# Copying the key tiles to the four row groups in a decoder layer: SBUF-to-SBUF transfers in place of selection products and PSUM copies

## The chip, the cores and the metric

The kernel runs on the 8 NeuronCores of one Trainium2 chip. Each core computes one of the 8 batch entries of a decoder layer and holds all weights itself; the cores exchange nothing. The metric is the device time in microseconds (us) of the slowest core. The kernel before the change took 254.27 us (median of 3 runs, 254.15 to 255.12).

## The reference, cut to what matters

```python
# per core: x [256, 1024], ctx [256, 1024]; 32 query heads, 8 key/value heads, head size 32
x = x + attn(layernorm(x), Wq, Wk, Wv, Wo)              # causal, rotary embedding on q and k
x = x + xattn(layernorm(x), ctx, Wq, bq, Wk, bk, Wv, bv, Wo, bo)   # no mask, no rotation
x = x + fp8_linear(layernorm(x), weight, weight_scale)  # 128-wide blocks quantised to fp8

# both attentions: 4 query heads share one key/value head
scores = einsum('kgqd,kmd->kgqm', q, k) / sqrt(32)
out = softmax(scores) @ v
```

A matrix product in float32 precision is made of three passes over rounded halves: high x high, low x high, high x low.

## The kernel before, in words

**Tiles and units.** All activations stand transposed: a projected tile is [128 features, 256 tokens]. The queries of an attention are eight such tiles, Q0.0 to Q0.7 (Q1.0 to Q1.7 in the second attention). One tile holds four query heads, on partitions 0-31, 32-63, 64-95, 96-127 (the four row groups), and makes a *unit* u of the attention; its four heads share key head u. The keys are two tiles of four key heads each, K0.0 and K0.1 (K1.0, K1.1). A projected tile lies in a PSUM bank, goes (in the first attention) through the rotation on VectorE (`tile_rotate`), and is then split into a high half by ScalarE (`tile_high`, semaphore `hi_ready`) and a low half by VectorE (`tile_low`, `lo_ready`) in one of four SBUF buffers `part0` to `part3`, used in turn by all 20 tiles in the order `TILE_NAMES`.

**Why keys are copied.** The scores of a unit are four matmuls of 32 rows that run on the four row groups, so key head u must stand on every row group. `keys` is [128, 8 heads, 2 halves, 256 tokens]. In the kernel before, TensorE makes the copies: `copied_keys` (L926 to L935) multiplies the split key tile by `pick`, a 0/1 matrix that GpSimd writes at the start, so that one 128x512 matmul puts one key head on all four row groups in one of the head banks 0 to 3; ScalarE copies two of the four results to `keys` and VectorE the other two (`copy_keys`, L324; its instructions stand under L502 and L330 in the profile). `KEYS_AT` puts the four groups of products into slots 6 and 10 of the first attention and slots 0 and 3 of the second. The first `maxima` of an attention waits for `keys_act` and `keys_dve`.

**Order of work.** Each attention is a written-out timeline of slots, the same loop on TensorE, ScalarE and VectorE; in each slot TensorE makes one eighth of a query projection (three 128x256 matmuls), and the steps of the units are placed by their offsets in `TIMES`, eight slots from unit to unit: `maxima` (scores for the row maxima, slot 13 or 12), the maxima turned (15), `scores` (23), exponentials on ScalarE (25), values and sums (30 or 29). A query tile's halves are made at slots 9 and 10 (8 and 9). `maxima` of unit 0 thus reads the keys at slot 13 in the first attention and slot 12 in the second. Unit 4 is the first to need K0.1 or K1.1, at slot 45 or 44.

**Buffers of the tiles.** `part_free` (L315) lets a tile into its buffer only when the tile four before it is read: for a key tile that was the last of its four products. Q0.2 and Q0.3 (and Q1.2, Q1.3) follow key tiles.

**Weights.** 44 chunks of 512 KB are loaded by SyncE (SP) in `LOAD_ORDER`, by `load_up_to` (L371), into a ring of 11 places and five places of other tensors. Before each load, SP waits until the place's chunk before it is used up. ScalarE makes the high half of a chunk (`split_hi`, L357, L502), at slots given by `HI_AT`, and GpSimd the low half (`split_lo`, L363) in the same order. All of SP's transfers go through one queue, which feeds all 16 DMA engines in order. O0.0 is the 13th chunk; its load waits for the end of K0.1, that of O0.1 for the end of Q0.0. The load of Q1.7 waits for the end of K1.0, that of O1.0 for the end of K1.1, that of O1.1 for the start of V1.1 at slot 15.

**Start.** GpSimd writes the constants one by one (`step`, L417), `pick` among them (L432); TensorE waits for all 12 of them, then runs 62 warm-up matmuls before the transposed x.

Of the kernel before, what the change touches and what calls it, by code (L numbers as in the profile page):

```python
# [58 lines left out]
for _name in CHUNK_NAMES:  # L59
    if _name[0] == "F" and int(_name[2:]) in F_PLACE:  # L60
        PLACE.append(F_PLACE[int(_name[2:])])
    else:
# [18 lines left out]
HEAD_BANKS, OUT_BANKS, WARM_BANK = (0, 1, 2, 3), (6, 7), 6  # L81
USE_BANK = ([(f"x{i}", i) for i in range(2 * TT)]
            + [("rows", 4), ("K0.0", 4), ("K0.1", 5), ("V0.0", 6), ("V0.1", 7)]
            + [(f"K0.{i} {g}", g) for i in range(K_CHUNKS) for g in range(G)]
            + [(f"Q0.{u}", 4 + u % 2) for u in range(UNITS)]
            + [("O0.0", 4), ("O0.1", 5), ("O0.2", 0), ("O0.3", 1)]
            + [("h0", 4), ("h1", 5), ("K1.0", 2), ("K1.1", 3), ("V1.0", 6), ("V1.1", 7), ("h2", 0), ("h3", 1)]
            + [(f"K1.{i} {g}", g) for i in range(K_CHUNKS) for g in range(G)]
            + [(f"Q1.{u}", 4 + u % 2) for u in range(UNITS)]
            + [("O1.0", 4), ("O1.1", 5), ("O1.2", 0), ("O1.3", 1)]  # L90
            + [("y0", 2), ("y1", 3), ("F.0", 7), ("F.1", 4), ("y2", 2), ("y3", 3), ("F.2", 5), ("F.3", 0)])
# [5 lines left out]
              + ["K1.0", "K1.1"] + [f"Q1.{u}" for u in range(UNITS)])  # L97
TILE = {n: t for t, n in enumerate(TILE_NAMES)}

KEYS_AT = [{6: "K0.0", 10: "K0.1"}, {0: "K1.0", 3: "K1.1"}]  # L100

PRODUCTS = ((0, 0), (0, 1), (1, 0))

# [23 lines left out]
               {(15, 0): range(8, 11), (16, 1): range(11, 13), (23, 0): range(13, 16)}]  # L127
VALUES_AT = 25
CONST_DMAS = 3
CONSTS = 12  # L130
PHASES = {"x": 0, "h": 1, "y": 2}

NORMS = [("x", range(TT))] + [(phase, range(tt, tt + 1)) for phase in "hy" for tt in range(TT)]
# [24 lines left out]
def decoder_layer(nc, x, ctx, chunks, bq2, bk2, bv2, bo2, wf_scale, cos_t, sin_t, out):  # L158
    stack = ExitStack()
    with stack:  # L160
# [37 lines left out]
        bo_sb = sb("bo_sb", [P, D], FP32)  # L198
        magic = bo_sb
        ident = sb("ident", [P, P], FP32)  # L200
        pick = sb("pick", [P, G, G, HD], FP32R)
        ones_r = sb("ones_r", [P, P], FP32R)
        minus_r = sb("minus_r", [P, P], FP32R)
        identb = sb("identb", [P, P], BF16)
# [73 lines left out]
        rotated = sem("rotated")  # L278
        hi_ready = sem("hi_ready")
        lo_ready = sem("lo_ready")  # L280
        keys_act = sem("keys_act")
        keys_dve = sem("keys_dve")
        max_full = sem("max_full")
        max_out = sem("max_out")
        maxes_turned = sem("maxes_turned")
# [29 lines left out]
        def part_free(engine, t):  # L315

            if t >= PARTS:
                name = TILE_NAMES[t - PARTS]
                if name[0] == "K":
                    wait_full(engine, f"{name} {G - 1}")  # L320
                else:
                    engine.wait_ge(score_full, unit_of(int(name[1]), int(name[3:])) + 1)

        def copy_keys(engine, copy, name, ready, copies):  # L324

            attn, i = int(name[1]), int(name[3:])
            at_least(engine, score_full, unit_of(attn, 0))
            for g in copies:
                wait_full(engine, f"{name} {g}")
                copy(keys[:, G * i + g, :, :], bank(f"{name} {g}").rearrange("p (w t) -> p w t", t=T))\  # L330
                    .then_inc(acc_out[BANK[f"{name} {g}"]], 1)
            engine.wait_ge(acc_out[BANK[f"{name} {copies[-1]}"]], TURN[f"{name} {copies[-1]}"] + 1)
            engine.sem_inc(ready, 1)

        def kt_view(t, cols):
            return t.rearrange("p (k n) -> p k n", n=cols)
# [30 lines left out]
        @block.sync  # L367
        def _(sp):
            loaded = [0]

            def load_up_to(c):  # L371
                while loaded[0] <= min(c, CHUNKS - 1):
                    n = CHUNK[LOAD_ORDER[loaded[0]]]
                    held = CHUNK_NAMES[BEFORE[n][-1]] if BEFORE[n] else "-"
                    if held[0] in "QK" or (held[0] == "V" and held[3:] == "1"):

                        wait_full(sp, held)
                    elif held[0] == "V":

                        sp.wait_ge(chunk_begun, CHUNK[f"V{held[1]}.1"] + 1)  # L380
                    elif BEFORE[n]:

                        sp.wait_ge(chunk_begun, BEFORE[n][-1] + 2)
                    elif PLACE[n][0] == "C":

                        wait_full(sp, "V1.1")
                    elif PLACE[n][0] == "H":

                        wait_full(sp, f"Q1.{UNITS - 1}")
                    elif PLACE[n][0] == "K":  # L390

                        sp.wait_ge(score_full, 2 * UNITS)
                    sp.dma_start(raw_place(n), chunks[n]).then_inc(raw_in[PLACE[n]], 16)
                    loaded[0] += 1

            for tt in range(TT):
                for half in range(2):
                    cols = slice(half * HALF, (half + 1) * HALF)
                    sp.dma_start(xres[:, tt, cols], x[tt, :, cols]).then_inc(x_in[2 * tt + half], 16)
            load_up_to(CHUNK["K0.1"])  # L400
            for dst, src in ((cos_sb, cos_t), (sin_sb, sin_t)):
                sp.dma_start(dst[:, :], src).then_inc(rope_in, 16)
            load_up_to(CTX_AFTER)
            for i in range(2):
                sp.dma_start(c_raw[1][:, i, :], ctx[:, i, :]).then_inc(ctx_in, 16)
            load_up_to(CONST_AFTER)
            for dst, src in ((bv_sb[:, :], bv2.unsqueeze(0).to_broadcast([P, KV])),
                             (ws_sb[:, :], wf_scale.rearrange("n k -> (n k)").unsqueeze(0).to_broadcast([P, KT * KT])),
                             (bo_sb[:, :], bo2.unsqueeze(0).to_broadcast([P, D]))):
                sp.dma_start(dst, src, allow_slow_non_contiguous=True).then_inc(const_in, 16)  # L410
            load_up_to(CHUNKS - 1)

        @block.gpsimd
        def _(pool):
# [11 lines left out]
            for m, by_key, by_row in ((mask_qk, -1, 1), (mask_kq, 1, -1)):  # L426
# [2 lines left out]
                                             base=0, pattern=[[by_key, P]], channel_multiplier=by_row))  # L429
            step(nc.gpsimd.tensor_scalar(minus_r[:, :], ident[:, :], -1.0, None, ALU.mult))  # L430
            step(nc.gpsimd.memset(ones[:, :], 1.0))
            step(nc.gpsimd.tensor_copy(pick[:, :, :, :], ident[:, :].rearrange("p (g d) -> p g d", d=HD).unsqueeze(2)  # L432
                                       .to_broadcast([P, G, G, HD])))
            step(nc.gpsimd.memset(ones_r[:, :].bitcast(FP32), 1.0))  # L434

            def split(c):
# [61 lines left out]
        def _(act):  # L498
# [33 lines left out]
            def timeline(attn):  # L532
                at = TIMES[attn]
                for sl in range(at.slots):
# [8 lines left out]
                                                 scale=SCALE).then_inc(exp_done, 1)  # L543
                    if (k := slot_task(sl, at.high)) is not None:
                        tile_high(f"Q{attn}.{k[0]}")
                    if sl - 1 in KEYS_AT[attn]:
                        copy_keys(act, scalar_copy, KEYS_AT[attn][sl - 1], keys_act, (0, 1))
                    if (k := late_task(sl, at.den)) is not None:

                        n = unit_of(attn, k[0])  # L550
# [57 lines left out]
        def _(dve):  # L608
# [146 lines left out]
            def timeline(attn):  # L755
                at = TIMES[attn]
                causal = attn == 0
                for sl in range(at.slots):
# [16 lines left out]
                        tile_rotate(f"Q{attn}.{k[0]}")  # L775
                    if (k := slot_task(sl, at.low)) is not None:
                        tile_low(f"Q{attn}.{k[0]}")
                    if sl - 1 in KEYS_AT[attn]:
                        copy_keys(dve, nc.vector.tensor_copy, KEYS_AT[attn][sl - 1], keys_dve, (2, 3))
                    if (k := late_task(sl, at.refine)) is not None:  # L780
                        n = unit_of(attn, k[0])
                        o, d = obank[n % 2], dbank[n % 2]
# [55 lines left out]
        def _(pe):  # L838
# [86 lines left out]
                    if k == KT - 1:  # L925
                        last.then_inc(acc_full[BANK[use]], 1)  # L926

            def copied_keys(name):

                t = TILE[name]  # L930
                pe.wait_ge(hi_ready, t + 1)
                pe.wait_ge(lo_ready, t + 1)
                for g in range(G):
                    use = f"{name} {g}"
                    nc.tensor.matmul(take_bank(use).rearrange("p (w t) -> p w t", t=T),  # L935
                                     pick[:, g, :, :].rearrange("p c d -> p (c d)"),
                                     part[t % PARTS][:, :, :], start=True, stop=True).then_inc(acc_full[BANK[use]], 1)

            def maxima(attn, u):

                causal, n, t = attn == 0, unit_of(attn, u), TILE[f"Q{attn}.{u}"]
                pe.wait_ge(hi_ready, t + 1)
                pe.wait_ge(lo_ready, t + 1)
                if u == 0:

                    pe.wait_ge(keys_act, (attn + 1) * K_CHUNKS)
                    pe.wait_ge(keys_dve, (attn + 1) * K_CHUNKS)

                at_least(pe, max_out, n * 2)
                at_least(pe, exp_done, (n - min(u, 1)) * 2)  # L950
                q = part[t % PARTS]
                if causal:
                    for g in range(G):
                        nc.tensor.matmul(by_block_of_heads[:, g, 0, 0:P], identb[:, :], mask_qk[:, :],
                                         start=True, stop=False)
                for qt in range(2):
                    nk = (qt + 1) * P if causal else S
                    for i, (a, b) in enumerate(PRODUCTS):
                        for g in range(G):
                            rows = slice(HD * g, HD * (g + 1))  # L960
                            last = nc.tensor.matmul(by_block_of_heads[:, g, qt, 0:nk], q[rows, a, qt * P:(qt + 1) * P],  # L961
                                                    keys[rows, u, b, 0:nk], start=i == 0 and not (causal and qt == 0),
                                                    stop=i == 2 and not (causal and qt), tile_position=(HD * g, 0))
                if causal:
                    for g in range(G):
                        last = nc.tensor.matmul(by_block_of_heads[:, g, 1, P:S], identb[:, :], mask_qk[:, :],
                                                start=False, stop=True)
                last.then_inc(max_full, 1)
# [68 lines left out]
            def timeline(attn):  # L1037
                at = TIMES[attn]
                for sl in range(at.slots):
# [14 lines left out]
                        transpose_maxima(attn, k[0])  # L1054
                    if (k := late_task(sl, at.scores)) is not None:
                        scores(attn, k[0])
                    if sl in KEYS_AT[attn]:
                        copied_keys(KEYS_AT[attn][sl])
                    if (k := slot_task(sl, at.maxes)) is not None:
                        maxima(attn, k[0])  # L1060
                for k in range(1, KT):
# [98 lines left out]
```

## Time and profile before

| | before |
|---|---|
| median of 3 runs | 254.27 us |
| profiled execution, device time | 255.72 us |
| its span on core 1, the slowest | 253.8 us |
| spans of the 8 cores | 250.9 to 253.8 us |
| TensorE matmul busy | 235.2 us, 93% |
| GpSimd / VectorE / ScalarE busy | 151.5 / 146.1 / 113.5 us |
| SP's queue | 28.22 MB, 34.8% of the 16 DMA engines' span |

The profiled execution's device time is 1.9 us above its span, which is counted from the first to the last instruction of the slowest core. Matmuls overlap in the array: a 128x256 matmul is listed with 0.28 us but the next starts 0.12 us later, so costs on TensorE are read from start to start.

### The profile page before, as it was taken

What the parts mean: (1) busy time and instruction counts of PE and PEld (TensorE: products, weight loads), DVE (VectorE), ACT (ScalarE), POOL (GpSimd) and SP (SyncE); (2) the same over time, 40 slices, a digit from 0 to 9 for tenths busy, and PEclk for the clock granted to TensorE, in tenths of its full rate; (3) what the DMA queues carried; (4) which work ended last, traced back from release to release, by engine and by line L of the source; (5) the groups of instructions that cost most, each with busy time, mean ns of one, the idle gap of its engine ahead of it and who ended that gap; (6) DMA issues with size and microseconds to landing.
All of it is one profiled execution on the core that took longest, in us unless ns stands there. A gap on an engine that the chain in (4) does not pass through costs nothing.

```text
span 253.8 us, 6126 instructions; the slowest of 8 cores (250.9 to 253.8 us)
## 1 busy us (share of the span) xinstructions
PE 235.2 (93%) x2595; PEld 195.7 (77%) x2595; DVE 146.1 (58%) x291; ACT 113.5 (45%) x180; POOL 151.5 (60%) x82
## 2 busy tenths in 40 slices
PE   1679999999999999999999999999999999989994
PEld 1669998878888767678899887788776767868783
DVE  2673755766668764245654554756765327999422
ACT  2364352347564644423267717776666562010000
POOL 5179844175499940304339999889988995050500
PEclk9979999999999999999999999999999999999999
DMA  7999615951222020007990259222207020000022
GB/s 130 315 323 323 231 46 177 308 163 48 86 83 85 3 85 1 3 0 179 312 322 20 51 199 331 85 85 83 86 3 252 0 85 0 3 0 0 0 85 83
DMA packets 9119, 29.66 MB, mean 117 GB/s; under 512 B 1146, under 2 KB 1540, under 8 KB 9092
## 3 DMA queue, kind: packets, MB, share of 16 engines
q1 hardware_dynamic: 8496, 28.22, 34.8%
q10 hardware_dynamic: 596, 1.05, 1.2%
q8 instruction: 21, 0.34, 0.5%
q14 instruction: 6, 0.05, 0.1%
HBM read 28.22 MB, written 1.05 MB: 115 GB/s over the span
## 4 chain that ended last, share of the span: by engine, by line
PE 75%; DVE 11%; ACT 5%; issue 3%; DMA 3%; POOL 1%; SPq 0%; DVEq 0%; ACTq 0%
PE acc L845 12%; PE acc L1021 10%; PE acc L847 10%; PE acc L846 10%; PE heads L1006 6%; PE heads L961 6%; PE heads L847 3%; PE heads L845 3%; PE heads L846 3%; DMA xres<-in_x 3%; DVE mx L772 2%; ACT probs_a L542 2%; PE heads L874 2%; ACT probs_b L542 2%; PE heads L935 1%
## 5 line engine op out<-in xcount | busy, mean ns | idle before, releaser
L363 POOL TENSOR_TENSOR w_lo<-w_raw,w_hi 128x1024 fp32r<-128x1024 f32 x43 | 102.8, 2410 | 65.7 <-ACT w_hi L502 65.7
L502 ACT ACTIVATE w_hi<-w_raw 128x1024 fp32r<-128x1024 f32 x43 | 44.3, 1058 | 2.8 <-POOL w_raw L453 1.8
L772 DVE TENSOR_REDUCE mx<-heads 128x4 fp32r<-128x1024 f32 (+1 forms) x32 | 33.5, 1088 | 17.6 <-PE heads L961 9.5
L845 PE MATMUL acc<-ht_hi,w_hi 128*128 128x256 f32 x144 | 43.3, 301 | 0.0
L846 PE MATMUL acc<-ht_hi,w_lo 128*128 128x256 f32 x144 | 40.6, 282 | 0.0
L847 PE MATMUL acc<-ht_lo,w_hi 128*128 128x256 f32 x144 | 40.6, 282 | 0.0
L845 PEld LDWEIGHTS acc<-ht_hi,w_hi 128*128 128x128 f32 x144 | 27.3, 190 | 4.4 <-issue 3.2
L846 PEld LDWEIGHTS acc<-ht_hi,w_lo 128*128 128x128 f32 x144 | 27.4, 190 | 0.2
L847 PEld LDWEIGHTS acc<-ht_lo,w_hi 128*128 128x128 f32 x144 | 27.4, 190 | 0.0
L542 ACT ACTIVATE probs_a<-heads 128x1024 f32<-128x1024 f32 (+1 forms) x16 | 13.8, 916 | 18.8 <-PE heads L1012 13.1
L542 ACT ACTIVATE probs_b<-heads 128x1024 f32<-128x1024 f32 (+1 forms) x16 | 13.8, 916 | 11.1 <-PE heads L1012 7.6
L845 PE MATMUL acc<-w_hi,on_hi 128*128 128x512 f32 x41 | 17.3, 423 | 0.3 <-DVE on_lo L791 0.3
L961 PE MATMUL heads<-keys,part 32*128 32x256 f32 (+1 forms) x384 | 15.5, 291 | 1.1 <-ACT probs_a L542 0.7
L847 PE MATMUL acc<-w_lo,on_hi 128*128 128x512 f32 x41 | 16.1, 392 | 0.0
L846 PE MATMUL acc<-w_hi,on_lo 128*128 128x512 f32 x41 | 16.0, 391 | 0.0
L791 DVE TENSOR_TENSOR on_lo<-acc,on_hi 128x256 fp32r<-128x256 f32 x16 | 6.7, 422 | 15.6 <-ACT on_hi L559 15.6
L1006 PE MATMUL heads<-part,keys 32*128 32x256 f32 (+1 forms) x384 | 15.6, 283 | 0.0
L867 PE MATMUL acc<-identb 128*128 128x128 bf16 x130 | 10.1, 250 | 5.4 <-POOL ones_r L434 5.4
L961 PEld LDWEIGHTS heads<-keys,part 32*128 32x128 f32 x384 | 12.4, 184 | 3.4 <-issue 2.3
L1006 PEld LDWEIGHTS heads<-part,keys 32*128 32x128 f32 x384 | 13.6, 185 | 1.1
L845 PE MATMUL heads<-w_hi,on_hi 128*128 128x512 f32 x35 | 13.8, 393 | 0.0
L867 PEld LDWEIGHTS acc<-identb 128*128 128x128 bf16 x130 | 9.6, 115 | 5.4 <-POOL ones_r L434 5.4
(213 smaller groups left out, 491.2 us busy)
## 6 DMA issues: line engine op xcount, KB each, us to landing
w_raw<-in_chunks SPq DMA_DIRECT2D x43, 512.0 KB, 6.2
xres<-in_x SPq DMA_DIRECT2D x4, 256.0 KB, 5.6
c_raw_lo<-in_ctx SPq DMA_DIRECT2D x2, 512.0 KB, 8.5
out_x<-xres ACTq DMA_DIRECT2D x4, 256.0 KB, 2.6
bo_sb<-in_bo SPq DMA_DIRECT2D x1, 512.0 KB, 7.2
c_raw_hi<-in_chunks SPq DMA_DIRECT2D x1, 512.0 KB, 6.9
c_raw_lo<-in_chunks SPq DMA_DIRECT2D x1, 512.0 KB, 7.7
h_raw_hi<-in_chunks SPq DMA_DIRECT2D x1, 512.0 KB, 5.7
```

What stands on the lines that cost most here:

```text
L363: tensor_tensor(lo, raw_place(c), hi.bitcast(FP32), ALU.subtract).then_inc(lo_split[PLACE[c]], 1)
L502: return nc.scalar.activation(dst, src, ACT.Copy)
L542: nc.scalar.activation(probs[n % 2][:, kt, :, q0:S], by_block_of_heads[:, :, kt, q0:S], ACT.Exp, scale=SCALE).then_inc(exp_done, 1)
L772: nc.vector.reduce_max(mx[n % 2][:, qt, :].rearrange("p (g d) -> p g d", d=HD)[:, :, 0], by_block_of_heads[:, :, qt, 0:nk], AX.X).then_inc ...
L791: nc.vector.tensor_tensor(on[1][:, u, :], obank[n % 2], on[0][:, u, :].bitcast(FP32), ALU.subtract).then_inc(on_lo, 1)
L845: high = nc.tensor.matmul(dst, left[0], right[0], start=first, stop=False)
L846: nc.tensor.matmul(dst, left[1], right[0], start=False, stop=False)
L847: return high, nc.tensor.matmul(dst, left[0], right[1], start=False, stop=last)
L867: nc.tensor.matmul(acc[WARM_BANK][:, 0:P], identb[:, :], identb[:, :], start=True, stop=True)
L961: last = nc.tensor.matmul(by_block_of_heads[:, g, qt, 0:nk], q[rows, a, qt * P:(qt + 1) * P], keys[rows, u, b, 0:nk], start=i == 0 and not ...
L1006: last = nc.tensor.matmul(by_block_of_heads[:, g, kt, q0:S], left, right, start=causal and i == 0 and kt == 0, stop=(i == 3 and kt == 1) i ...
L1021: last = nc.tensor.matmul(dst[HD * g:HD * (g + 1), q0:S], left(kt), probs[n % 2][:, kt, g, q0:S], start=kt == 0, stop=kt == 1, tile_positi ...
```

## The change

The keys are copied by DMA. After the loads of O0.0, O0.1, Q1.7 and O1.0, SP waits for the two halves of K0.0, K0.1, K1.0 and K1.1 and issues 16 transfers for each: 4 key heads x 4 row groups, each from 32 partitions of the split tile to 32 partitions of `keys`, 2 KB per partition, 64 KB. `pick`, its products, the four bank turns and the eight copies each on ScalarE and VectorE are gone. TensorE waits at each unit's `maxima` for that unit's four transfers (`keys_in[u]`), and a query tile that follows a key tile in its buffer waits for all 16.

```diff
-            + [(f"K0.{i} {g}", g) for i in range(K_CHUNKS) for g in range(G)]
-            + [(f"K1.{i} {g}", g) for i in range(K_CHUNKS) for g in range(G)]
-KEYS_AT = [{6: "K0.0", 10: "K0.1"}, {0: "K1.0", 3: "K1.1"}]
+KEYS_AFTER = {"O0.0": "K0.0", "O0.1": "K0.1", "Q1.7": "K1.0", "O1.0": "K1.1"}
-CONSTS = 12
+CONSTS = 11
-        pick = sb("pick", [P, G, G, HD], FP32R)
-        keys_act = sem("keys_act")
-        keys_dve = sem("keys_dve")
+        keys_in = [sem(f"keys_in{u}") for u in range(NKV)]
...
                 if name[0] == "K":
-                    wait_full(engine, f"{name} {G - 1}")
+                    for g in range(G):
+                        wait_keys(engine, int(name[1]), G * int(name[3:]) + g)
...
-        def copy_keys(engine, copy, name, ready, copies):
...
+        def wait_keys(engine, attn, u):
+
+            engine.wait_ge(keys_in[u], 16 * G * (attn + 1))
...
+            def keys_to_row_groups(name):
+
+                attn, i, t = int(name[1]), int(name[3:]), TILE[name]
+                sp.wait_ge(hi_ready, t + 1)
+                sp.wait_ge(lo_ready, t + 1)
+                at_least(sp, score_full, unit_of(attn, 0))
+                for u in range(G * i, G * i + G):
+                    head = slice(HD * (u % G), HD * (u % G + 1))
+                    for g in range(G):
+                        sp.dma_start(keys[HD * g:HD * (g + 1), u, :, :].bitcast(FP32), part[t % PARTS][head, :, :].bitcast(FP32))\
+                          .then_inc(keys_in[u], 16)
...
                     loaded[0] += 1
+                    if CHUNK_NAMES[n] in KEYS_AFTER:
+                        keys_to_row_groups(KEYS_AFTER[CHUNK_NAMES[n]])
...
-            step(nc.gpsimd.tensor_copy(pick[:, :, :, :], ident[:, :].rearrange("p (g d) -> p g d", d=HD).unsqueeze(2)
-                                       .to_broadcast([P, G, G, HD])))
...
-                    if sl - 1 in KEYS_AT[attn]:
-                        copy_keys(act, scalar_copy, KEYS_AT[attn][sl - 1], keys_act, (0, 1))
...
-                    if sl - 1 in KEYS_AT[attn]:
-                        copy_keys(dve, nc.vector.tensor_copy, KEYS_AT[attn][sl - 1], keys_dve, (2, 3))
...
-            def copied_keys(name):
...
-                if u == 0:
-
-                    pe.wait_ge(keys_act, (attn + 1) * K_CHUNKS)
-                    pe.wait_ge(keys_dve, (attn + 1) * K_CHUNKS)
+                wait_keys(pe, attn, u)
...
-                    if sl in KEYS_AT[attn]:
-                        copied_keys(KEYS_AT[attn][sl])
```

## Rows read from the trace of the kernel before

**Rows 1.** The page: TensorE's busy time, and the shares of the closing chain.
```profile
PE 235.2 (93%) x2595; PEld 195.7 (77%) x2595; DVE 146.1 (58%) x291; ACT 113.5 (45%) x180; POOL 151.5 (60%) x82
...
PE 75%; DVE 11%; ACT 5%; issue 3%; DMA 3%; POOL 1%; SPq 0%; DVEq 0%; ACTq 0%
```

**Rows 2.** Instructions of the tile pick: count, ns min/median/max, first and last start, form.
```profile
L935 PE MATMUL heads<-part,pick x16: 389/396/398, 28.3 to 136.8; 128*128 128x512 f32 x16
L432 POOL CAST pick<-ident x1: 609/609/609, 4.4 to 4.4; 128x512 fp32r<-128x512 f32 x1
```

**Rows 3.** Chain in order of time, start us, us: first and last of four groups.
```profile
28.48 0.93 PE heads L935 x4
...
136.22 0.93 PE heads L935 x4
```

**Rows 4.** Copies out of PSUM in the first attention, from the tile keys.
```profile
L502 ACT ACTIVATE keys<-heads x4: 593/596/605, 28.7 to 33.2; 128x512 fp32r<-128x512 f32 x4
L330 DVE CAST keys<-heads x4: 681/686/692, 29.2 to 34.1; 128x512 fp32r<-128x512 f32 x4
```

**Rows 5.** TensorE's timeline, start us, us: first maxima of either attention, first of Q1.2.
```profile
35.54 0.40 PE L954 MATMUL heads<-mask_qk,identb 128*128 128x128 bf16 x4
...
140.30 0.98 PE L961 MATMUL heads<-keys,part 32*128 32x256 f32 x24
...
144.87 0.36 PE L845 MATMUL acc<-ht_hi,w_hi 128*128 128x256 f32 x1
```

**Rows 6.** VectorE's timeline, start us, us: low halves of K0.0 and K1.0.
```profile
25.11 0.42 DVE L679 TENSOR_TENSOR part<-acc,part 128x256 fp32r<-128x256 f32 x1 [0.45 <-ACT part L524]
...
128.70 0.48 DVE L683 SCALAR_TENSOR_TENSOR part<-heads,bias_sb,part 128x256 fp32r<-128x256 f32 x1
```

**Rows 7.** Line 393 on SP's queue in four windows: O0.0; Q1.7; O1.0; O1.1 to O1.3.
```profile
L393 SPq DMA_DIRECT2D w_raw<-in_chunks x1: 328/328/328, 25.7 to 25.7; - x1
DMA to landing us min/median/max: 4.5/4.5/4.5
...
L393 SPq DMA_DIRECT2D w_raw<-in_chunks x1: 328/328/328, 127.3 to 127.3; - x1
...
L393 SPq DMA_DIRECT2D w_raw<-in_chunks x1: 327/327/327, 130.2 to 130.2; - x1
...
L393 SPq DMA_DIRECT2D w_raw<-in_chunks x3: 328/428/428, 142.7 to 143.5; - x3
DMA to landing us min/median/max: 4.4/5.6/6.4
```

**Rows 8.** SP's timeline, start us, us: issues one behind the other.
```profile
47.52 0.43 SPq L410 DMA_DIRECT2D ws_sb<-in_ws  x1
47.99 0.99 SPq L410 DMA_DIRECT2D bo_sb<-in_bo  x1
```

**Rows 9.** DMA queue of SP on the page: packets, MB, share of 16 engines.
```profile
q1 hardware_dynamic: 8496, 28.22, 34.8%
```

**Rows 10.** Windows of 1 us: engines' busy shares, TensorE's granted clock, DMA share, GB/s.
```profile
16.00:17.00 1.00, 1.00 (x6) 0.64 (x6) 0.47 (x2) 0.71 (x2) 1.00 (x1) 0.50 1.11 336
...
29.00:30.00 1.00, 1.00 (x9) 0.94 (x8) 0.79 (x2) 0.83 (x2) 1.00 (x1) 1.00 0.27 107
```

**Rows 11.** ScalarE's timeline, start us, us: splits of late chunks, and what follows them.
```profile
143.00 2.94 ACT L502 ACTIVATE w_hi<-w_raw 128x1024 fp32r<-128x1024 f32 x3
149.15 0.48 ACT L528 ACTIVATE part<-acc,bias_sb 128x256 fp32r<-128x256 f32 x1 [3.21 <-issue]
...
153.86 2.00 ACT L502 ACTIVATE w_hi<-w_raw 128x1024 fp32r<-128x1024 f32 x2
157.04 0.39 ACT L553 ACTIVATE rden<-acc 128x256 f32<-128x256 f32 x1 [1.17 <-PE acc L1021]
```

**Rows 12.** GpSimd's timeline, start us, us: nine low halves, Q1.2 first.
```profile
140.53 21.17 POOL L363 TENSOR_TENSOR w_lo<-w_raw,w_hi 128x1024 fp32r<-128x1024 f32 x9
```

**Rows 13.** Core 1 in the table of cores, and its warm-up on TensorE's timeline.
```profile
core 1: 253.8 us, clock 0.993
...
5.38 5.02 PE L867 MATMUL acc<-identb 128*128 128x128 bf16 x62 [5.38 <-POOL ones_r L434]
```

More of the change, by code:

```diff
@@ L319, in part_free @@
                 if name[0] == "K":
-                    wait_full(engine, f"{name} {G - 1}")
+                    for g in range(G):
+                        wait_keys(engine, int(name[1]), G * int(name[3:]) + g)
                 else:
                     engine.wait_ge(score_full, unit_of(int(name[1]), int(name[3:])) + 1)
-        def copy_keys(engine, copy, name, ready, copies):
[L326 to L333, printed above, removed]
+        def wait_keys(engine, attn, u):
+            engine.wait_ge(keys_in[u], 16 * G * (attn + 1))
         def kt_view(t, cols):
@@ L926, in output_step @@
                         last.then_inc(acc_full[BANK[use]], 1)
-            def copied_keys(name):
[L930 to L937, printed above, removed]
             def maxima(attn, u):
```

## The prediction, made before the changed kernel was run

> **What bounds the kernel now.** I read the page first: TensorE is busy for 235.2 of 253.8 us, and 75% of the chain that ended last is TensorE's own work [rows 1]. Of the rest, most lies at the start (x must arrive) and at the end (norm and quantisation), where nothing is changed. So the second view is the chain in order of time, looked at where the change cuts: it passes through all four groups of selection products, each as a piece of 0.93 us [rows 3]. There TensorE waits for nobody; whatever is taken out of its queue moves all that follows. The third view is SP's queue, because the change moves the work there: the issues are sparse, the DMA engines are mostly idle after the first 30 us, and 34.8% is all that the queue uses [rows 9].
>
> **The change, part by part.** I sum against the profiled execution.
>
> *Products removed.* 16 matmuls of 128x512 [rows 2]. Their listed 396 ns overlap, so the price is the chain's: 4 groups of 4 at 0.93 us = 3.72 us, two groups (1.86 us) before the first maxima of each attention [rows 3]. All of it is on the path that sets the end.
>
> *Copies removed.* 8 on ScalarE at 0.596 us and 8 on VectorE at 0.686 us [rows 4]: 4.8 and 5.5 us of engine time. Neither engine holds TensorE up in these slots, so I count 0. They can only help: in both attentions the halves of Q0.0 or Q1.0 stand behind these copies or behind splits that stand behind them, and so come no later against the maxima.
>
> *The constant removed.* 0.609 us on GpSimd at 4.4 us [rows 2]. The warm-up, which starts at 5.38 us on a GpSimd release [rows 13], starts some 0.6 us earlier; the first real work waits for x, so the gain is 0. What it may cost is a rival below.
>
> *Transfers added: the pitch of the issues.* SP issues 64. Two issues back to back start 0.47 us apart (47.52 and 47.99); one with 0.33 us of its own is the shortest load [rows 7], and 0.99 us the longest here [rows 8]. A 64 KB issue has a quarter of the rows of a load, yet the 32 KB `ws` issue takes 0.43 us too. I take 0.47 us, with 0.37 and 1.03 us (the durations plus the gap of 0.04) as ends. 16 issues are then 7.5 us, the four for one unit 1.9 us.
>
> *Transfers added: the DMA engines.* 8496 packets took 34.8% of 16 x 253.8 us, 0.166 us each [rows 9]. A transfer of 32 rows is 2 packets an engine, some 0.33 us: less than the pitch of the issues, so the issues set the pace wherever the queue is empty.
>
> *First attention.* K0.0's low half is done at 25.53 [rows 6], O0.0 is issued by 26.0 [rows 7]. Unit 0's four transfers are issued by 26.0 + 1.9 = 27.9, behind loads that keep the engines busy until about 29.3 (0.27 in the window 29 to 30) [rows 10]. O0.0 lands at 30.2 [rows 7], so about 1.0 us after its data; unit 0 lands at 29.3 + 4 x 0.33 + 1.0 = 31.6. TensorE comes to the first maxima at 35.54 - 1.86 = 33.68 [rows 5]. It is 2.1 us early: cost 0, and the 1.86 us are kept. K0.0's last issue ends at 33.5, O0.1's load is issued there, K0.1's block ends near 41.5. Units follow every 7.5 to 8 us, unit 4 at slot 45, so none waits. Behind SP's waits stand only loads of O0 chunks, the context and the biases, all used tens of slots later.
>
> *Second attention*, in the times of before, to which only the 1.86 us of its own two groups is applied. Q1.7 is issued at 127.3 [rows 7]; K1.0's low half is done at 129.18 [rows 6]. Unit 0 is issued by 131.1; Q1.7's load in front of it lands by 133.7 (6.4 us, the slowest of the three in [rows 7]), so unit 0 lands by about 135.0, and is wanted at 140.30 - 1.86 = 138.44 [rows 5]: 3.4 us early. What stands behind is tighter. O1.0's load moves from 130.2 to 129.2 + 7.5 = 136.7 and lands by 143.1; ScalarE's third split at 143.00 + 1.96 - 1.86 = 143.1 wants it, and has 3.21 us of idle time before its next duty at 149.15 [rows 11]. K1.1's block follows, so O1.1 is issued at 129.2 + 0.5 + 15.0 = 144.7 and O1.2 at 145.1, in place of 142.7 and 143.1; they land 4.4 and 5.6 us later [rows 7], at 149.1 and 150.7. ScalarE wants them at 153.86 - 1.86 = 152.0 and 153.0 [rows 11]. Cost 0, with 2.3 us to spare: this is the cover that hides the 30 us of issuing, and it holds up to a pitch of 0.56 us (129.2 + 0.5 + 32p + 4.4 = 152.0), or 0.60 us with the 1.17 us that ScalarE idles before 157.04.
>
> *What is late next.* GpSimd's part of Q1.2 does not depend on the products. It starts at 140.53, is one of nine in 21.17 us, and ends near 142.9 [rows 12]; TensorE would begin Q1.2 at 144.87 - 1.86 = 143.01 [rows 5]. No slack is left: I charge 0.05 us (0 to 0.3).
>
> *Waits added.* TensorE's wait per unit and the wait for all 16 before Q0.2, Q0.3, Q1.2, Q1.3 enter their buffers fall long after the transfers by the times above: 0.
>
> *Sum.* -3.72 + 0.05 = -3.67 us: 255.72 becomes 252.05 us for the profiled execution. That one lies 1.45 us above the median, and shows why: core 1 had a clock of 0.993, at the lower of the two levels (0.50, 1.2 GHz) at 16 to 17 us [rows 10, 13]. Against the median, 254.27 - 3.67 = 250.6 us.
>
> **A page's rule against the change.** The row says 0.33 us of the engines for such a transfer [rows 9]. The Trainium skill, "DMA: Bandwidth & Descriptors", section "Measured (HBM→SBUF, 128 partitions, SWDGE, issued from GpSimd)", has 0.95 us of DMA time for 64 KB and warns that transfers below that size are mostly overhead. By the row the sum stands; taken as an estimate of the pitch, 0.95 us would be past the break-even of 0.56 us, and the kernel slower by some 7 us. No transfer of this kind is in the trace.
>
> **The rivals.**
> *Slower: the pitch.* If 64 small transfers go at 0.71 us or more each, O1.1 is the place: it would land at 134.1 + 32p against 153.2 (152.0 plus 1.17), and ScalarE stands in front of the exponentials that TensorE needs. At p = 0.71 the 3.7 us are used up; at the upper end, 1.03 us, it lands at 167.1, 13.9 us late, net 10 us slower: 264.4 us. For it: only the 0.99 us issue, behind a full queue [rows 8]. Against: all others take 0.33 to 0.43. 0.09.
> *Clock.* The warm-up ends 0.6 us earlier while x comes when it comes, so TensorE idles longer before its first transposes, and core 1, which idled there, is the one that then showed the lower clock [rows 10, 13]. If this now happens to some core in most runs, 1.45 us come back: 252.0 us. For it: the idle time grows on all cores. Against: one core of eight in this execution. 0.14.
> *Unit 0 late in the first attention.* If the four transfers cost 1.03 us each they land at 29.3 + 4.1 + 1.0 = 34.4, 0.7 us late; if landing too takes 2 us, 1.7 late: about 252.3 us. 0.07.
> *Hidden anyway.* The products fill time in which TensorE would have waited, so 254.3 us. Against it speaks the chain; for it only that VectorE's maxima are pieces of 11% [rows 1], and these follow the maxima rigidly. 0.08.
>
> **How the numbers follow.** The forecast holds 0.62, the rivals 0.09, 0.14, 0.07, 0.08. A measurement here can tell about 0.5%, 1.27 us, from no change. Forecast, clock and unit 0 late are faster: 0.83. Hidden: 0.08 the same. The pitch: 0.09 slower. The range reaches from 249.6 (the copies off ScalarE and VectorE, and the smaller overheads, giving 1 us more) to 252.8 us (clock plus a late unit), and leaves out the last two.
>
> **What would show it.** Right: no L935; the first maxima near 33.7 us and, in the second attention, near 136.6 (138.44 less the first 1.86); issues on SP 0.4 to 0.5 us apart; no idle time of TensorE in front of L954 or L961 put down to `keys`; ScalarE's split of O1.1 not waiting for a DMA. Wrong: issues 0.7 us or more apart, TensorE's idle time grown by more than 1 us around slots 12 to 30 of either attention, or a lower clock at 15 us on more cores than one.

## The result: slower, by 1.8%

The changed kernel took 258.94 us (median of 5 runs, 258.23 to 261.05) against 254.25 us for the kernel before (median of 5, 253.83 to 255.12): ratio 1.018, 95% interval 1.0147 to 1.0212. The forecast was 250.6 us. Here and below medians are of all runs, while ratios and intervals leave out runs in a slow state (one die behind the other at a lower clock, or the time over 1.5% above the kernel's fastest), so a ratio can differ from the quotient of two medians.

The page of the changed kernel, from core 4, its slowest, shows what was taken out and where the time came back. TensorE is as busy as before although 16 products are gone, in a longer span; the columns are those of [rows 1], and the last row is of the page's list of DMA issues (count, KB each, median us to landing).

```profile
span 259.3 us, 6140 instructions; the slowest of 8 cores (248.7 to 259.3 us)
PE 236.1 (91%) x2579; PEld 195.9 (76%) x2579; DVE 138.7 (53%) x283; ACT 109.4 (42%) x172; POOL 150.3 (58%) x81
...
PE 64%; DMA 9%; DVE 9%; ACT 6%; SPq 6%; issue 4%; POOL 1%; ACTq 0%; DVEq 0%
...
L504 ACT ACTIVATE w_hi<-w_raw 128x1024 fp32r<-128x1024 f32 x43 | 44.5, 1058 | 11.5 <-DMA w_raw<-in_chunks 10.6
...
keys<-part SPq DMA_DIRECT2D x64, 64.0 KB, 2.3
```

The chain that ended last was 75% TensorE, 3% DMA and nothing of SP's queue [rows 1]; now DMA is 9% and SP's queue (SPq) 6%. ScalarE, which waited 0.4 us for weight loads on the slowest core before (2.6 us at most on any core), waits 10.6 us for them.

SP's timeline (start us, us, what, count) gives the four blocks of 16 transfers, with the loads around them:

```profile
23.72 11.00 SPq L370 DMA_DIRECT2D keys<-part  x16
34.76 0.58 SPq L395 DMA_DIRECT2D w_raw<-in_chunks  x1
35.44 10.01 SPq L370 DMA_DIRECT2D keys<-part  x16
...
130.47 11.20 SPq L370 DMA_DIRECT2D keys<-part  x16
141.71 0.58 SPq L395 DMA_DIRECT2D w_raw<-in_chunks  x1
142.40 11.73 SPq L370 DMA_DIRECT2D keys<-part  x16
154.17 3.24 SPq L395 DMA_DIRECT2D w_raw<-in_chunks  x5
```

and all 64 issues as one group (ns min/median/max):

```profile
L370 SPq DMA_DIRECT2D keys<-part x64: 507/591/2307, 23.7 to 151.8; - x64
DMA to landing us min/median/max: 2.0/2.3/8.3
```

One issue takes 0.59 us, 0.63 from start to start; with the few longer ones a block takes 43.94 / 4 = 11.0 us, 0.69 us an issue. A load's issue had 0.33 to 0.43 us in [rows 7]; right behind a block it takes 0.58 us here (at 34.76 and 141.71). The load of O1.1, issued at 142.7 before [rows 7], goes out at 154.17. What that does is on ScalarE's timeline, the counterpart of [rows 11]:

```profile
151.43 1.94 ACT L544 ACTIVATE probs_a<-heads 128x1024 f32<-128x1024 f32 x2 [2.29 <-PE heads L990]
159.48 1.06 ACT L504 ACTIVATE w_hi<-w_raw 128x1024 fp32r<-128x1024 f32 x1 [6.11 <-DMA w_raw<-in_chunks]
160.78 1.06 ACT L504 ACTIVATE w_hi<-w_raw 128x1024 fp32r<-128x1024 f32 x1 [0.24 <-DMA w_raw<-in_chunks]
...
162.46 0.46 ACT L530 ACTIVATE part<-acc,bias_sb 128x256 fp32r<-128x256 f32 x1
162.82 1.93 ACT L544 ACTIVATE probs_b<-heads 128x1024 f32<-128x1024 f32 x2
```

ScalarE stands 6.11 us in front of the split of O1.1, and the exponentials of unit 1 are behind it in its queue. TensorE's timeline has the two places where it idled (in brackets: how long, and for whom):

```profile
34.06 0.58 PE L938 MATMUL heads<-mask_qk,identb 128*128 128x128 bf16 x4 [2.64 <-DMA keys<-part]
...
164.89 1.65 PE L945 MATMUL heads<-keys,part 32*128 32x256 f32 x24 [3.94 <-ACT probs_b L544]
```

The first is unit 0 of the first attention, the second ScalarE's lateness. After each of them the granted clock on this core (third figure from the end) was at the lower of its two levels, 0.50, which is 1.2 GHz:

```profile
30.00:35.00 5.00, 2.36 (x24) 1.99 (x27) 0.00 (x0) 0.45 (x1) 4.26 (x2) 0.83 0.61 165
35.00:40.00 5.00, 5.00 (x44) 4.78 (x41) 2.03 (x3) 0.00 (x0) 0.00 (x0) 0.50 0.63 196
...
160.00:165.00 5.00, 1.06 (x12) 0.89 (x11) 1.77 (x4) 4.50 (x8) 4.38 (x2) 0.80 1.02 417
165.00:170.00 5.00, 5.00 (x57) 2.65 (x57) 2.78 (x3) 2.25 (x3) 3.90 (x3) 0.51 0.52 208
```

35 to 40 us shows the price: TensorE is busy all the time, at half speed. Each episode gave up 5 x (0.17 + 0.50) or 5 x (0.20 + 0.49), about 3.4 us of full clock. As an estimate some 3 us of the first and 5 x 0.49 = 2.5 us of the second (165 to 170) fell into time in which TensorE worked; the rest fell into its idle time. The table of cores has the same kernel without the lower clock:

```profile
core 4: 259.3 us, clock 0.972
core 5: 248.7 us, clock 1.000
```

Core 5 issued at nearly the same pace (10.3 us a block), idled 1.35 us for the keys and 0.74 us for ScalarE, kept its clock, and ended 10.6 us earlier. Of these, 4.5 us are idle time (2.64 + 3.94 against 1.35 + 0.74) and some 5.5 us clock. But the lower clock does not follow every idle time: cores 0, 3 and 7 idled 2.3, 2.9 and 2.7 us for the keys of the first attention and kept 2.4 GHz. Core 3:

```profile
PE heads L938 <- DMA keys<-part: 2.9, 1, 2.9
...
34.00:36.00 2.00, 2.00 (x37) 1.86 (x34) 0.89 (x2) 0.00 (x0) 0.00 (x0) 1.00 0.64 172
```

In the second attention the six cores that idled 2.0 to 4.3 us for ScalarE fell to the lower level; cores 0 and 5, with 1.7 and 0.7 us, did not. The metric takes the slowest core, so the core with both idle times and both drops of the clock sets it.

### The profile page after: what moved, and what is told of

It reads as the page before. It is cut to its first block, busy times and chain, and to the rows that moved or that the text cites. A ratio compares the mean times of both kernels' runs of the same rounds, so it can differ in the third digit from the quotient of the medians.

```text
span 259.3 us, 6140 instructions; the slowest of 8 cores (248.7 to 259.3 us)
## 1 busy us (share of the span) xinstructions
PE 236.1 (91%) x2579; PEld 195.9 (76%) x2579; DVE 138.7 (53%) x283; ACT 109.4 (42%) x172; POOL 150.3 (58%) x81
## 3 DMA queue, kind: packets, MB, share of 16 engines
q1 hardware_dynamic: 11568, 32.42, 39.6%
## 4 chain that ended last, share of the span: by engine, by line
PE 64%; DMA 9%; DVE 9%; ACT 6%; SPq 6%; issue 4%; POOL 1%; ACTq 0%; DVEq 0%
PE acc L843 10%; PE acc L1005 10%; PE acc L844 9%; PE acc L845 9%; DMA w_raw<-in_chunks 6%; PE heads L990 5%; PE heads L945 5%; SPq L370 5%; DMA keys<-part 3%; PE heads L845 3%; PE heads L843 3%; PE heads L844 3%; ACT probs_b L544 2%; ACT probs_a L544 2%; PE heads L938 1%
## 5 line engine op out<-in xcount | busy, mean ns | idle before, releaser
L504 ACT ACTIVATE w_hi<-w_raw 128x1024 fp32r<-128x1024 f32 x43 | 44.5, 1058 | 11.5 <-DMA w_raw<-in_chunks 10.6
L945 PE MATMUL heads<-keys,part 32*128 32x256 f32 (+1 forms) x384 | 16.9, 310 | 4.8 <-ACT probs_b L544 4.2
L945 PEld LDWEIGHTS heads<-keys,part 32*128 32x128 f32 x384 | 13.6, 201 | 7.2 <-issue 6.2
L544 ACT ACTIVATE probs_b<-heads 128x1024 f32<-128x1024 f32 (+1 forms) x16 | 13.8, 915 | 10.6 <-PE heads L996 7.9
L845 PE MATMUL heads<-w_lo,on_hi 128*128 128x512 f32 x35 | 13.7, 390 | 0.0
```

What stands on the lines that cost most here:

```text
L504: return nc.scalar.activation(dst, src, ACT.Copy)
L544: nc.scalar.activation(probs[n % 2][:, kt, :, q0:S], by_block_of_heads[:, :, kt, q0:S], ACT.Exp, scale=SCALE).then_inc(exp_done, 1)
L845: return high, nc.tensor.matmul(dst, left[0], right[1], start=False, stop=last)
```

## The experiments

Theory A: the loss is in the second attention, where two blocks of 16 issues delay the load of O1.1. Theory B: it is in the first, where unit 0's transfers stand behind loads. Theory C came with the second set: the start, where the warm-up ends 0.6 us earlier. Ratios are to the kernel before, on the same chip as the kernel itself; there it had medians of 255.3 to 255.5 us. Some expectations below start from 254.25 us, so their times lie about 1.2 us too low for this comparison. The change as made has its ratio of 1.018 from its own comparison and was not run again beside these.

**K1.1's block moved three loads back.**

```diff
-KEYS_AFTER = {"O0.0": "K0.0", "O0.1": "K0.1", "Q1.7": "K1.0", "O1.0": "K1.1"}
+KEYS_AFTER = {"O0.0": "K0.0", "O0.1": "K0.1", "Q1.7": "K1.0", "O1.3": "K1.1"}
```

> As the changed kernel, but the block of 16 transfers for K1.1 is issued after the load of O1.3, not after that of O1.0. Theory A (64 KB transfers are issued 0.63 us apart, so two blocks take 22 us of SP's queue, the load of O1.1 lands 6 us after ScalarE wants it in the second attention, ScalarE stands in front of the exponentials and TensorE idles there, then runs at the lower clock): O1.1 is issued 11 us earlier, ScalarE's waits for a DMA at slots 23 to 29 of the second attention fall from 8.7 us (core 1) to under 2 us, time about 253.5 us, against 258.9 for the change as made. Theory B (the loss is the first attention's: unit 0's transfers stand behind 512 KB loads, TensorE idles 0.5 to 2.6 us in front of its first maxima and then has the lower clock): no change, 258 to 259 us.

Measured: 254.82 us, ratio 0.998 (0.994 to 1.003), so 2% less than the change's ratio of 1.018, by one word. ScalarE's timeline on the slowest core (4) has the splits of O1.1 and O1.2 back to back, with no wait in front:

```profile
152.78 1.94 ACT L544 ACTIVATE probs_a<-heads 128x1024 f32<-128x1024 f32 x2 [2.29 <-PE heads L990]
154.61 2.00 ACT L504 ACTIVATE w_hi<-w_raw 128x1024 fp32r<-128x1024 f32 x2
```

Theory A holds for the larger part; the time is 1.3 us above its 253.5. The core still idled 2.8 us for unit 0's keys in the first attention and had the lower clock after it.

**K0.0's block moved ahead of two loads.**

```diff
+KEYS_AFTER = {"Q0.6": "K0.0", "O0.1": "K0.1", "Q1.7": "K1.0", "O1.0": "K1.1"}
```

> As the changed kernel, but the block of 16 transfers for K0.0 is issued after the load of Q0.6, so ahead of the loads of Q0.7 and O0.0 (1 MB). Theory A (the loss is the second attention's, from loads late behind 32 transfers): unit 0's wait in the first attention goes (0.5 to 2.6 us), the second attention is as it was; 257 to 258 us. Theory B (the loss is the first attention's idle time and the clock after it): about 253 us.

Measured: 258.11 us, ratio 1.009 (1.006 to 1.012). No core idles for the keys in the first attention, while ScalarE waits 8.4 us for loads on the slowest core: the smaller loss is gone, the larger stayed. Theory B alone falls. Taken with the change's 1.018 from its own comparison, the smaller loss is some 0.9%.

**Transfers in one attention only** (products, bank turns, copies and the constant kept in the other).

```diff
-KEYS_AT = [{6: "K0.0", 10: "K0.1"}, {0: "K1.0", 3: "K1.1"}]
+KEYS_AT = [{}, {0: "K1.0", 3: "K1.1"}]               # in the second kernel: [{6: "K0.0", 10: "K0.1"}, {}]
+KEYS_AFTER = {"O0.0": "K0.0", "O0.1": "K0.1"}        # in the second kernel: {"Q1.7": "K1.0", "O1.0": "K1.1"}
...
-                if u == 0:
-                    pe.wait_ge(keys_act, (attn + 1) * K_CHUNKS)
-                    pe.wait_ge(keys_dve, (attn + 1) * K_CHUNKS)
+                if attn == 0:       # in the second kernel: attn == 1
+                    wait_keys(pe, u)
+                elif u == 0:
+                    pe.wait_ge(keys_act, K_CHUNKS)
+                    pe.wait_ge(keys_dve, K_CHUNKS)
```

> Transfers in the first attention as in the change; selection products, PSUM copies and the constant kept for the second. Theory A (loss in the second attention): 254.25 - 1.86 + 0.5 to 2.6 us of waiting of unit 0, so 253 to 255 us. Theory B (loss in the first attention): 257 us or more.

> Selection products in the first attention as before the change; transfers in the second. Theory A (loss in the second attention): 254.25 - 1.86 + 5 to 6 = 257 to 258 us, with TensorE idle and at the lower clock after the exponentials of unit 1 on most cores. Theory B (loss in the first attention): 254.25 - 1.86 = 252.4 us.

Measured: first only 256.18 us, ratio 1.001 (0.997 to 1.005); second only 258.72 us, ratio 1.015 (1.011 to 1.019). The second attention makes the loss. The first alone loses again what its products, 1.86 us, should save (253 to 255 us was expected): core 2 in that kernel idles 3.0 us for keys and then runs at the lower clock:

```profile
PE heads L977 <- DMA keys<-part: 3.0, 1, 3.0
...
34.00:36.00 2.00, 2.00 (x30) 1.58 (x29) 0.00 (x0) 0.00 (x0) 0.00 (x0) 0.50 0.57 127
36.00:38.00 2.00, 2.00 (x12) 2.00 (x13) 1.45 (x2) 0.00 (x0) 0.00 (x0) 0.50 0.90 306
```

**All blocks at better places.**

```diff
+KEYS_AFTER = {"Q0.6": "K0.0", "O0.1": "K0.1", "O1.0": "K1.0", "O1.3": "K1.1"}
```

> The transfers of the change, 64 of 64 KB, with the blocks at other places of SP's queue: K0.0 after the load of Q0.6, K0.1 after O0.1, K1.0 after O1.0, K1.1 after O1.3. Theory A+B (two losses, each from what a block of 10 to 11 us stands before or behind in SP's queue, and the clock after each idle time; the removed products are worth 3.7 us): no idle time of TensorE before its first maxima, ScalarE's waits for DMAs under 3 us in all, no core at the lower clock after 30 us; 3.7 us below the kernel before, ratio 0.985. Rival (something else of the transfers costs time, such as SBUF traffic beside TensorE): ratio 0.995 or more although the waits are gone.

Measured: 253.86 us, ratio 0.9935 (0.990 to 0.997). The same 64 transfers make the kernel faster, but by 0.65%, not by 1.5%. No core had the lower clock between 30 us and the last microseconds; cores 2, 3 and 5 had it in the first 24 us. That is what Theory C was formed for, and partly the rival that the prediction called the clock.

The tables of cores of all runs split the rest. Cores with a mean clock of 0.997 or more took 251.3 us on average in the kernel before (526 cores in 74 runs) and 248.6 us here (63 in 11): 2.7 of the 3.72 us are there when the clock is not lowered. The rival, some other cost of the transfers, has room for 1.0 us at most and is not excluded.

**What an issue costs: each transfer cut in two.**

```diff
-                        sp.dma_start(keys[HD * g:HD * (g + 1), u, :, :]...
+                        for b in range(2):
+                            sp.dma_start(keys[HD * g:HD * (g + 1), u, b, :]...
```

> The change with each transfer cut into two of 32 KB (high half, low half): 128 issues, same bytes, same rows each. If an issue costs 0.59 us of SP by itself, the pitch stays at 0.63, a block takes 20 us, and the loads of O1.1 to O1.3 are 30 us late: 275 us or more. If the cost goes by bytes, the pitch is near 0.33 and the time as the change's, 259 us.

Measured in a single run: 294.51 us. SP's queue, half the bytes an issue:

```profile
L371 SPq DMA_DIRECT2D keys<-part x128: 507/591/1590, 24.4 to 186.1; - x128
DMA to landing us min/median/max: 1.8/1.9/4.4
...
144.11 21.13 SPq L371 DMA_DIRECT2D keys<-part  x32
```

The median is the same 591 ns, and a block of 32 takes 21 us. The cost goes by issues, not by bytes.

**The same copies in 7 issues a tile.** A tile is written four times, rolled by one more row group each time, and the matmuls read the roll that holds their head.

```diff
-                for u in range(G * i, G * i + G):
-                    ...
+                for r in range(G):
+                    sp.dma_start(keys[HD * r:P, G * i + r, :, :]..., part[t % PARTS][0:P - HD * r, :, :]...)
+                for r in range(1, G):
+                    sp.dma_start(keys[0:HD * r, G * i + r, :, :]..., part[t % PARTS][P - HD * r:P, :, :]...)
...
-                                                    keys[rows, u, b, 0:nk], ...
+                                                    keys[rows, G * (u // G) + (g - u) % G, b, 0:nk], ...
```

> The 7 transfers a tile at the very places of the change (after O0.0, O0.1, Q1.7, O1.0). Theory A (the number of issues in front of the load of O1.1 made the loss of the second attention): no waits of ScalarE over 2 us in the second attention; the wait of unit 0 in the first attention stays or grows by 1 us, as its four transfers (640 KB) still stand behind the 512 KB loads: 2 to 3 us above the rolled kernel with the first block ahead of these loads, ratio 0.99 to 1.0. Theory B (loss in the first attention alone): as the change, 1.015 or more.

> The same copies by 7 transfers a tile, 28 in all: the tile is written four times, each rolled by one more row group (128, 96, 64 and 32 partitions, then the wrapped rests of 32, 64 and 96), and the matmuls of a row group read the roll that holds their head. Blocks after Q0.6, O0.1, Q1.7 and O1.0. If an issue costs its 0.6 us whatever it moves, a block is 7 x 0.63 = 4.4 us, the loads of O1.1 to O1.3 go out as early as before, and the whole 3.7 us are kept: ratio 0.985, equal to or below the 64 transfers at better places. If the cost goes by rows or bytes, a block takes 10 us again and this kernel is near the change as made, 1.01.

Measured: at the places of the change 256.48 us, ratio 1.007 (1.004 to 1.010); with K0.0's block after Q0.6 253.16 us, ratio 0.9936 (0.991 to 0.997), where 0.985 was expected. SP's queue in the latter, with 256 KB in the largest transfer:

```profile
L370 SPq DMA_DIRECT2D keys<-part x16: 499/586/1287, 25.1 to 133.8; - x16
...
127.02 2.39 SPq L370 DMA_DIRECT2D keys<-part  x4
129.45 1.87 SPq L373 DMA_DIRECT2D keys<-part  x3
```

32, 64 and up to 256 KB: 0.59 us each; a block is 4.3 us and in the second attention ScalarE waits for no load. The kernel at the old places loses it all in the first attention: unit 0 now needs 640 KB, which stand behind the same loads, and core 0 waits 5.1 us for them, where the longest such wait in the change was 2.9:

```profile
PE heads L941 <- DMA keys<-part: 5.1, 1, 5.1
```

I had expected 0.99 to 1.0 there; all eight cores idled, 1.1 to 5.1 us, and had the lower clock after it or at the start.

**The constant alone.** The kernel before, with `pick` written last and the warm-up not waiting for it.

```diff
+            step(nc.gpsimd.memset(ones_r[:, :].bitcast(FP32), 1.0))
             step(nc.gpsimd.tensor_copy(pick[:, :, :, :], ...
-            step(nc.gpsimd.memset(ones_r[:, :].bitcast(FP32), 1.0))
...
-            pe.wait_ge(consts, CONSTS)
+            pe.wait_ge(consts, CONSTS - 1)
...
+                pe.wait_ge(consts, CONSTS)           # in front of the products
```

> The kernel before, with one part of the change done alone: GpSimd writes the constant pick last, and TensorE's warm-up does not wait for it, so it starts 0.6 us earlier, as in the change; everything else as before. Theory C (the earlier end of the warm-up leaves TensorE idle longer before the transposes of x, and more cores then show the lower clock at 14 to 20 us): 0.3 to 1.5 us above the kernel before, ratio 1.001 to 1.006. Rival (the start is as it was): ratio 1.000.

Measured: 256.63 us, ratio 1.0038 (1.0012 to 1.0063), with nothing changed but the start of the warm-up, 0.7 us earlier (4.7 us in place of 5.38 in [rows 13]). The slowest core's windows are the counterpart of [rows 10]:

```profile
14.00:16.00 2.00, 1.29 (x6) 1.29 (x7) 1.85 (x3) 0.14 (x1) 2.00 (x2) 0.52 0.97 326
16.00:18.00 2.00, 2.00 (x17) 1.64 (x16) 1.35 (x2) 1.62 (x4) 0.88 (x1) 0.50 1.05 334
18.00:20.00 2.00, 2.00 (x22) 2.00 (x21) 0.04 (x1) 2.00 (x3) 1.35 (x1) 0.50 1.00 324
```

Three cores of eight had it in this profile, one in that of the kernel before. Over all runs, 28 cores in 12 had a mean clock of 0.995 or less, against 24 in 27 of the kernel before on the same chip. So the outcome of Theory C holds: an earlier warm-up costs 0.4%. Its mechanism is not shown. In this profile the three cores with the lower clock idled 0.87, 1.03 and 1.75 us in front of the first transposes, the other five 0.79 to 1.62 us. And in the profile of the change itself no core had the lower clock at the start, so the loss seen there is not this one.

**More warm-up, and a better first block.**

```diff
-WARM_UP = {"before x": 62, ...
+WARM_UP = {"before x": 70, "between": 10, ...
...
             for tt in range(TT):
+                if tt == 1:
+                    warm_up("between")
                 transpose_in("x", tt)
```

> The 28 rolled transfers with the first block after Q0.6, and 70 warm-up matmuls in place of 62, so that the warm-up ends where it did before the change. Theory C (the missing 2 us between the measured ratio of 0.9935 and the 0.985 of the removed products are the clock at the start): no more than one core of eight at the lower clock at 14 to 20 us, ratio 0.987 to 0.990. Rival (they are waits of single cores for keys and for loads): 0.993 as without it.

> As the one with 70 warm-up matmuls, and 10 more between the transposes of the two halves of x, where TensorE idles 1.6 us on most cores for VectorE. Theory C: the lower clock at the start is gone on all cores, ratio 0.985 to 0.988. Rival: 0.993; or above that, if the 10 matmuls hold the second transposes up.

> As the one with 10 more matmuls between the transposes, but K0.0 goes by 16 transfers of 64 KB in the order of the units, so that unit 0 needs 256 KB and not 640; the other three tiles go by 7 transfers. Unit 0's wait of up to 1.5 us on three cores of the rolled kernel goes, and with it the lower clock after it: 0.3 to 1 us below the all-rolled one, ratio 0.984 to 0.986. Rival (K0.0's longer block delays the loads of Q0.7 and O0.0 past ScalarE's need): equal or slower.

| rolled, K0.0 after Q0.6 | median us | ratio | 95% interval |
|---|---|---|---|
| 62 warm-up matmuls | 253.16 | 0.9936 | 0.991 to 0.997 |
| 70 | 253.29 | 0.991 | 0.988 to 0.994 |
| 70 and 10 between the transposes | 252.19 | 0.989 | 0.985 to 0.992 |
| the same, K0.0 by 16 small transfers | 250.94 | 0.982 | 0.978 to 0.986 |

Each step is about as large as its interval, so no single step is shown; the way from the first row to the last is. The two in the middle came out above their expectations (0.987 to 0.990 and 0.985 to 0.988), the last below its own. The cores with a mean clock of 0.995 or less fell from 2.5 a run to 2.3, 1.6 and none. The last is the fastest kernel of the study, 1.8% below the kernel before, and its table of cores shows why it also has the smallest spread (250.71 to 251.09, in 4 runs only):

```profile
core 6: 247.2 us, clock 0.998
core 7: 249.1 us, clock 1.000
```

These are its fastest and its slowest core, and all eight lie within 1.9 us; in the change they lay 10.6 us apart.

## Why the prediction was wrong, step by step

- **The removed products, 3.72 us: the right direction, somewhat too large as far as is known.** No kernel shows them alone. On cores with a mean clock of 0.997 or more, the best kernel took 248.3 us on average against 251.3 before: 3.0 us. Its whole gain of 4.4 us (255.33 - 250.94) holds the clock of the slowest core too. Where the other 0.7 us went is not shown.
- **The pitch of the issues: this step failed.** I took 0.47 us from loads [rows 8]; it was 0.63, and 0.69 with the longer ones. A transfer out of SBUF was not in the trace, and I took the nearest row as its value because 64 KB looked smaller than 512 KB. The two experiments on size show that size has no part in it. I also read the rows too kindly: "all others take 0.33 to 0.43" and 0.99 us as the longest does not hold. On the same core of the kernel before, the issue of `sin_sb` took 0.62 us, one of the two of the context 1.63 us and one of a weight load 2.33 us:

```profile
5.88 0.62 SPq L402 DMA_DIRECT2D sin_sb<-in_sin  x1
...
38.91 2.10 SPq L405 DMA_DIRECT2D c_raw_lo<-in_ctx  x2
```

  My break-even was 0.56 us, so the real value lay inside my ends of 0.37 and 1.03, on the wrong side of the break-even.
- **The rival named "the pitch": the right mechanism and place, not the size.** O1.1, ScalarE's split, the exponentials behind it. By its formula 0.69 us gives a landing at 129.7 + 22.1 + 4.4 = 156.2, 3.0 us after 153.2; TensorE idled 3.94 us on the slowest core, 0.74 on the fastest. I gave it 0.09 and let the forecast rest on a cover of 2.3 us. The pitch alone does not make the kernel slower: by the same formula 3.0 us late against 3.72 us removed is still 0.7 us faster, and 4.7 us slower was measured. The next two steps are the rest.
- **The cost of being late: mis-sized.** I priced lateness at its own length, and the clock at the start only. On core 4 the two idle times, 6.6 us, came with stretches at 1.2 GHz that cost some 5.5 us more.
- **Unit 0 in the first attention: failed.** Forecast to land at 31.6 us, 2.1 us early; on core 4 its fourth transfer, issued at 25.6, took the maximum of 8.3 us and landed at 33.9, and six of the eight cores waited 0.6 to 2.9 us. The two loads in front took 9.8 to 11.4 us to land, where I had 4.5 for O0.0 from [rows 7]. That was the shortest of the eight cores: on the other seven of the kernel before O0.0 took 5.3 to 8.2 us. I had read how soon the engines fell quiet from one core's window [rows 10].
- **The constant removed, cost 0: its rival held when measured alone.** A ratio of 1.0038 is 1.0 us, of the 1.45 us that the rival named for a core that is hit. In the profile of the change it did not show, and the idle time that the rival gave as the reason does not tell the cores with the lower clock from the others.
- **The DMA engines' part of a transfer, 0.33 us: too high, and without effect.** The queue has 3072 packets more, 3 an engine for each transfer and not 2. As an estimate from its shares on the two pages of the profile, (39.6% of 259.3 us - 34.8% of 253.8 us) / 64 is 0.22 us. The issues set the pace, as forecast.
- **The Trainium skill's figure of 0.95 us for 64 KB** ("DMA: Bandwidth & Descriptors", section "Measured (HBM→SBUF, 128 partitions, SWDGE, issued from GpSimd)") is time of the DMA engines, for a load from HBM that GpSimd issues. It was therefore no measure of the pitch, which is SP's time: 0.63 us here. The Trainium skill's page "DMA: Bandwidth & Descriptors", section "Issuing engines are not separate DMA queues", calls the sequencer's time to start a DMA usually small relative to the DMA itself. Here it was 0.59 us of SP an issue against some 0.22 us of the DMA engines and 2.0 us at least to landing, and the queue of issues was what counted.
- **Waits of ScalarE and VectorE for buffers, the copies taken off them, Q1.2's low half: as forecast**, none shows up among the costs.

What makes one core fall to the lower clock after an idle time and another not stays open, and with it how the 4.7 us of the median divide; the split above is that of one execution.

## What to carry to other kernels

Before work is moved from an engine to a DMA queue, multiply the number of issues by the longest plausible issue time, and look up which load stands behind the last of them and which engine stands in front of that load: moving one block by three loads was worth 2%. Take the issue times from all rows and the landing times from all cores, not from the nearest ones. Where the range of an unmeasured price includes the break-even, the forecast should not rest on one side of it. Fewer, larger issues cost the same each here (up to 256 KB); and an idle time on TensorE is to be priced with the clock that may follow it, on the worst core.

## What the runs showed of the hardware

An SBUF-to-SBUF transfer occupied SP for 0.59 us (median; 0.50 at least) at 32, 64 and up to 256 KB, where a 512 KB load from HBM took 0.33 us after a pause, 0.43 behind another and 0.58 right behind a block of transfers. Whether the source in SBUF or the state of the queue makes the difference was not tested. In the median they landed in 2.3 us (64 KB, core 4 of the change) and 1.9 us (32 KB); behind loads in up to 8.3 us (64 KB) and 11.2 us (the rolled kernel at the places of the change).

TensorE's clock fell to the lower level after single idle times of 2.6 and 3.9 us on core 4 of the change and stayed there for 6.8 us each time. Idle time alone does not decide it: in front of the first maxima, core 3 of the change kept its level after 2.9 us, while core 4 of the rolled kernel with K0.0 after Q0.6 lost it after 1.5 us.
